# Last expert stage: transposes between the two products, up weights issued by SyncE, output pairs from block 11

**Trace summary.** How to read it: one execution, slowest core, us unless ns; L and a number is a source line. 1 busy time by engine, 2 the same in 40 slices (tenths; PEclk the granted TensorE clock), 3 DMA queues, 4 the chain that set the end, 5 groups by cost and what they waited for, 6 DMA issues and landing times. The chain is left out here.

```text
span 252.5 us, 6120 instructions
## 1 busy us (share of the span) xinstructions
PE 212.5 (84%) x1481; PEld 183.3 (73%) x1481; DVE 182.1 (72%) x776; ACT 129.6 (51%) x389; POOL 128.1 (51%) x208
## 2 busy tenths in 40 slices
PE   3659698976799965989999999999929989999970
PEld 2126584446697853579999999999918988999960
DVE  4968886539928569747777777777751899889882
ACT  2323454362453146346666666666525656677760
POOL 4577777500327020555445445443777778707840
PEclk9999999999799555579999999999995999999995
DMA  0149318998554340133453444354673454535411
GB/s 14 34 121 307 114 40 247 353 312 170 109 140 101 39 147 13 27 77 101 102 117 99 110 100 107 72 142 97 144 209 94 150 154 137 168 108 145 139 42 34
DMA packets 38646, 31.17 MB, mean 123 GB/s; under 512 B 7122, under 2 KB 31196, under 8 KB 38612
## 3 DMA queue, kind: packets, MB, share of 16 engines
q1 hardware_dynamic: 32708, 19.79, 30.6%
q0 software_dynamic: 3072, 6.18, 9.3%
q10 hardware_dynamic: 2832, 4.80, 6.1%
HBM read 23.54 MB, written 7.60 MB: 123 GB/s over the span
## 5 line engine op out<-in xcount | busy, mean ns | idle before, releaser
L624 POOL DMA_INDIRECT hg<-h_rows,map x39 | 37.0, 947 | 44.6 <-PE bank L1086 31.8
L1090 PE MATMUL bank<-hgT,ws 128*128 128x128 f32 x312 | 42.8, 282 | 0.0
L1110 PE MATMUL bank<-w,hid 128*128 x312 | 41.3, 275 | 0.0
L1090 PEld LDWEIGHTS bank<-hgT,ws 128*128 128x128 f32 x312 | 39.5, 199 | 0.0
L638 POOL DMA_INDIRECT big<-expert_rows,lohi x32 | 31.9, 998 | 13.3 <-issue 8.5
L1110 PEld LDWEIGHTS bank<-w,hid 128*128 128x128 f32 x312 | 38.0, 192 | 0.1
L810 ACT ACTIVATE hid<-bank,bh 128x128 f32<-128x128 f32 x78 | 24.3, 363 | 25.4 <-PE bank L1090 25.4
L849 ACT ACTIVATE hid<-bank,bh 128x128 f32<-128x128 f32 x88 | 25.1, 368 | 8.9 <-PE bank L1090 8.9
L1498 DVE TENSOR_SCALAR hid<-bank,bh 128x128 f32<-128x128 f32 x78 | 23.8, 346 | 7.7 <-PE bank L1090 6.3
L820 ACT ACTIVATE ws<-w 128x512 f32 x39 | 24.6, 630 | 7.4 <-issue 4.7
L1090 PE MATMUL bank<-big,ws 128*128 x176 | 26.2, 296 | 0.8 <-ACT big L837 0.8
(11 more groups left out here) (349 smaller groups left out, 412.7 us busy)
## 6 DMA issues: line engine op xcount, KB each, us to landing
ws<-in_L_cond_Wi_dram ACTq DMA_DIRECT2D x18, 256.0 KB
b2blk<-in_L_cond_exp_b_dram SPq DMA_DIRECT2D x39, 64.0 KB
expert_rows<-es SPq DMA_DIRECT2D x39, 64.0 KB
expert_rows<-es SPq DMA_DIRECT2D x9, 256.0 KB, 3.5
w<-in_L_cond_exp_w_dram SPq DMA_DIRECT2D x1, 2048.0 KB, 15.8
gb<-in_L_cond_gamma_dram SPq DMA_DIRECT2D x22, 64.0 KB, 3.9
gb<-in_L_cond_beta_dram SPq DMA_DIRECT2D x22, 64.0 KB, 4.0
h_rows<-big SPq DMA_DIRECT2D x4, 256.0 KB, 2.3
```

The source lines that it names most:

```text
L624: pool.indirect_dma_start(out=hg[:, b % RING, :], out_offset=None, in_=hdram, in_offset=bass.IndirectOffsetOnAxis(ap=map1[:, b:b + 1], axi ...
L1090: last = mm(ps[2 + 2 * (c // 2) + u][:, c % 2 * P:(c % 2 + 1) * P], ws[:, w, c * P:(c + 1) * P], rows, start=True, stop=True)
L1110: last = mm(ps[6 + u][:, 0:D], hid[:, u, c, :], w2[:, bass.ds(e, 1), c, :], start=(c == 0), stop=(c == FC - 1))
```

**Starting point.**

| | us |
|---|---|
| median of three runs | 253.09 |
| lowest, highest | 251.67, 254.33 |
| the profiled execution, its own time | 254.24 |
| span of the profile | 252.5 |
| TensorE busy | 212.5 (84%) |
| VectorE busy | 182.1 (72%) |
| ScalarE busy | 129.6 (51%) |
| GpSimd busy | 128.1 (51%) |

**Computes.**

```python
# layer 3: one expert for each sample
h = gelu(einsum('bsh,bhi->bsi', x, Wi[expert_idx]) + bi[expert_idx][:, None, :])   # 128 -> 512
o = einsum('bsi,bih->bsh', h, Wo[expert_idx]) + bo[expert_idx][:, None, :]         # 512 -> 128
r = o + x
y = (r - mean(r)) * rsqrt(var(r) + 1e-12)
x = y * gamma[expert_idx][:, None, :] + beta[expert_idx][:, None, :]
# layer 4: neighbouring features turned by theta and phi of the sample
out = stack([x0*ct + x1*st, -x0*st + x1*ct, x2*cp + x3*sp, -x2*sp + x3*cp], axis=-1)
```

**Patch.** The first pair of blocks is finished at block 11 and not 12, and the later ones are shifted; GpSimd's power for pair 4 stands ahead of its first store. On TensorE the transpose of tile j+2 stands behind the up product of block j+1 and ahead of the down product of block j, where it stood ahead of both. On ScalarE the copy of that transpose stands behind the Gelu of block j+1. The 18 loads of up weights are issued by SyncE: 14 ahead of its stores, and the last four each ahead of the stores of a block.

```diff
-FINISH = {12: (0, 1), 13: (2, 3), 14: (4,), 15: (5,), 16: (6,), 17: (7,)}
+FINISH = {11: (0,), 12: (1, 2), 13: (3, 4), 14: (5,), 16: (6,), 17: (7,)}
 ...
+            def weights2(j):
+
+                w = (NB1 + j) % RING
+                sp.wait_ge(up2_ps, j - RING + 1)
+                sp.dma_start(ws[:, w, :], up_weights2(expert2[j])).then_inc(wi_ready[w], 16)
+
+            for j in range(RING, NB2 - RING):
+                weights2(j)
             for j in range(1, NB2 - ALONE, 2):
+                if NB2 - RING + j // 2 < NB2:
+                    weights2(NB2 - RING + j // 2)
                 out_of_block(j, samples_of(j, SPT))
 ...
             power(0, 4)
+            power(4, 1)
             rows_out(0)
-            power(4, 1)
             rows_out(2)
 ...
                 last.then_inc(hid2_sb, 1)
-                if j + RING < NB2:
-
-                    w = (NB1 + j) % RING
-                    act.dma_start(ws[:, w, :], up_weights2(expert2[j + RING])).then_inc(wi_ready[w], 16)
-
             act.activation(gelu0, mhalf[:, 0:2], ACT.Gelu)
-            expert2 = registers(ON_ACT, bex2i[0:1, 0:NB2], E - 1)
 ...
             for j in range(NB2 - 1):
+                residual2(j + 1, (j + 1) % RING)
+                hidden2(j + 1, (j + 1) % RING)
                 if j + LAG < TILES:
                     columns2(j + LAG)
-                residual2(j + 1, (j + 1) % RING)
-                hidden2(j + 1, (j + 1) % RING)
 ...
             for j in range(NB2):
+                if j + 1 < NB2:
+                    up2(j + 1, (j + 1) % RING)
                 if j + LAG < TILES:
                     rows_T2(j + LAG)
-                if j + 1 < NB2:
-                    up2(j + 1, (j + 1) % RING)
                 down2(j, j % RING)
```

**Estimate beforehand.** Last stage bound by VectorE at 2.66 us a block, then by TensorE's own order at 2.28; a lead of up to 0.6 us and a loss of 1.45 summed to +0.8: likeliest 253.9 us, range 251.8 to 256.0.

**After the run.** Change in run time: +2.1%.

The changed kernel takes 258.08 us (median of 10 runs, 255.88 to 260.95) beside 252.52 us for the kernel before (10 runs, 251.4 to 256.89): a ratio of 1.0209, 95% interval 1.0164 to 1.0254, or 4.1 to 6.4 us more. The ratio is of fast runs alone (those at most 1.5% above the fastest of their kernel), and the profiled execution of the change is not one of them. Its own time is 261.33 (span 259.6), partly because its last stage begins late. The first transpose of that stage starts at 191.44 us, in the kernel before at 188.78, although the work ahead of it was left alone.

What follows compares the result with a forecast made beforehand.

Steps and rivals of the forecast that it cites:

- Moving 18 load issues off ScalarE: ScalarE, last stage: issuing the 18 loads elsewhere was to free its queue but not its arithmetic; given no gain.
- the last block, which sets the end: Last stage: earlier pairs were to fill idle VectorE time and leave the last block, taken to set the end, in place.
- the loop: Last stage, ScalarE and TensorE: copy, up product, Gelu, 2.57 us a block; fits under 2.66, then loses 1.45 us against 2.28.
- the lead of up to 0.6 us: Last stage's first part: TensorE, at 2.57 us a block under VectorE's 2.66, may gain 7 x 0.09 = 0.6 us.
- forecast sum: Last stage: possible 0.6 us lead in the first part and 1.45 us loss in the second, summed to +0.8 us.
- The way to slower that was named: SyncE: last four loads between blocks of four stores make loads 19 to 21 and stores behind them some 3 us late: 256.5.

**Why the prediction was wrong.**

The main cause of the slowdown is SyncE's queue of DMA issues. Its 42 stores of the output run without a wait from the first to the last one, and the kernel ends 1.5 us after that issue, before the change and after it. The change puts four loads of up weights, those for blocks 18 to 21, ahead of and among these stores. The first of the four waits for block 14's up product, and finished data waits behind it for 4.2 us. Issuing only these four from ScalarE again, with all else of the change kept, gave 1.0029 of the time before (0.9989 to 1.0069), where the full change has 1.0209 (1.0164 to 1.0254). The reordering of the transpose (on TensorE) and of its copy (on ScalarE) acts through this queue: it delays the up product that the load waits for. Three kernels that have the first of these loads ahead of SyncE's stores differ only in that order; their first store came 41.7, 39.9 and 37.8 us after the stage's first transpose, each time 1.0 us behind that product, and their times were 1.0209, 1.0107 and 1.0032 of before.

The forecast was 253.9 us, 0.8 over the time before; 258.08 was measured. Point by point:

- Failed: "Moving 18 load issues off ScalarE frees its queue only, not the arithmetic; I give it nothing." It priced the engine that gave the loads away and not the one that took them. The first store came 3.02 us later, counted from the stage's first transpose, and the queue of stores and loads lasted 1.41 longer. With the loads on SyncE and transpose and copy in their old places, the time was 1.0107 of before (1.0054 to 1.0159).
- Failed: "the last block, which sets the end". The end is set by the queue of stores, and not by the work of TensorE and VectorE on that block. In the kernel before, a wait that held the first store 5.0 us back, with nothing else changed, cost 4.0 us (ratio 1.0157, 1.0100 to 1.0214). With ScalarE's copy put ahead of the Gelu again, TensorE finished 2.14 us earlier than before, and the time did not fall (1.0032, 0.9998 to 1.0067). SyncE's timeline in the kernel before has the same queue: 42 stores in 23.49 us, the last one issued 1.5 us ahead of the span's end.
- Right in kind: the loop, in which the copy waits for the Gelu, the next up product for the copy and the next Gelu for that product. 2.57 us a block was forecast, 2.64 measured; most of the difference is the step from the start of the up product to the Gelu, 1.19 and not 1.15. Blocks 10 to 15 lost 1.80 us, where 1.45 was the forecast.
- Off in size: the lead of up to 0.6 us that TensorE was to gain while VectorE is the bound. From block 3 to block 10 it was 0.17 (18.46 us after, 18.63 before), as 2.64 leaves little room under 2.66. In all TensorE ended 2.22 us later in the profile and not the 0.8 of the forecast sum. Of that 0.49 came ahead of block 3, where profiles with the same order on TensorE differ; in three other kernels with that order it ended 1.4 to 1.6 later. By itself that costs little: with all loads back on ScalarE, TensorE still ended 1.4 us later than before, and the time was 1.0046 (0.9996 to 1.0097).
- The way to slower that was named, loads between SyncE's stores that make the stores behind them late, is part of what happened. It had 256.5 us as its price, and slower by over 1% a chance of 0.16. It named the loads of blocks 19 to 21 and not that of block 18, whose wait for a late TensorE holds the first store; nor did it see that all later stores follow without a wait.

The two parts of the loss don't simply add up. With the four loads taken away and the loop kept, the time is within 0.7% of before. With the loads kept and only the copy put back ahead of the Gelu, it is too, but there TensorE runs ahead of the kernel before, and the earlier first store (37.8 and not 38.7) makes up for the longer queue. With transpose and copy both in their old places TensorE has no such lead, and half of the loss stays (1.0107). How much each single issue that takes over 1 us adds to the length of the queue was not isolated, and the earlier finishing of pairs was not tested alone.

The Trainium skill's page "DMA: Bandwidth & Descriptors" (section Issuing engines are not separate DMA queues) says that issuing from several engines saves only the issuing time, usually small relative to the DMA itself. Here that time is not small: 42 stores of 16 KB, with the register instructions between them, take 23.49 us of SyncE's queue, and this sets the end. And more than issuing time was saved when the four loads went back to ScalarE: the queue was 1.54 us shorter than with the change, and the first store also came 3.24 us earlier, as the wait for block 14 had left the queue.

**What to carry to other kernels.**

Before moving a DMA issue to another engine, read that engine's own queue to the end of the span: if its last issue stands at the end, most of what is put in front is paid: here a first store held back by 5.0 us cost 4.0. A load that waits for a late event must not stand ahead of stores whose data is ready, as they stood 4.2 us behind it here. Putting each load behind its block's stores took half of the loss away (1.0108 of before and not 1.0209); leaving the four late loads on ScalarE, which follows these up products with its Gelu, took it away as far as can be told (1.0029). And when a reordering moves a wait off one engine, draw the new loop through all engines and compare its length with the step it replaces.

**What was not expected of the hardware.**

Stores of 16 KB on SyncE's queue start about 0.50 us apart, some 0.26 us apart, though the median issue takes 0.31; single issues took 1.61 us in the kernel before, 1.26 with the change, and 0.36 at most in the kernel before with its first store held back. The last stage's first transpose came between 186.12 and 191.44 us in the eight profiles, although the computation ahead of it is the same, so that a comparison of one span with another can hold several us that the change has no part in.
